# Two halved cross-attentions and the feed-forward between them in one block; the first cross-attention loaded wide

### What is the reference?

```python
qh = _split_heads(q)                       # layer 0: 16 heads of 8, keys = values = ctx (4, 77, 128)
kh, vh = _split_heads(encoder_k), _split_heads(encoder_v)
scores = jnp.einsum('bhqd,bhkd->bhqk', qh, kh) + encoder_attention_mask
weights = jax.nn.softmax(scores, axis=-1)
ctx = jnp.einsum('bhqk,bhkd->bhqd', weights, vh)
...
return jax.nn.relu(ctx @ wo_w.T + wo_b)
```

### Which lines change?

The first cross-attention gets its spread keys and values from DRAM, made by the host, batch by batch, together with x and the mask in four pieces each. The block of loading and statistics is gone: the statistics of the first two batches come ahead of the pipeline, those of the other eight tiles inside its steps, five tiles ahead. The conversions of constants stand in its last steps, and the clearing of zero rows and the later loads behind its own loads.

The two halved cross-attentions and the feed-forward become one block, `middle`, with one PSUM tensor of 8 banks; `halved_attention` holds the steps of `cross_attention_halved`, unchanged, as functions. GpSimd scales the integer weights in place in three steps of the first of the two attentions, and clears the spread arrays of the second piece by piece in its 16 steps. The products of keys and values and the first transposes of the feed-forward come ahead of the attention's last step. The units of the feed-forward run on over the batches, and the second attention's pipeline starts ahead of the last batch's residual. The code of the new functions is cut here to what differs from the old ones.

```diff
+def first_attention(nc, g, scale, gate, arrays):
...
+        AHEAD, FIRST_TILES = 5, 2 * TPB
+        def first_of(t):
+            return t // TPB + 1 if t < FIRST_TILES else 2 + t - FIRST_TILES + 1
...
+        def _(sp):
+            x_rows = arrays["x"].rearrange("(t p) d -> p t d", p=P)
+            def load_batch(b):
+                own = slice(b * TPB, (b + 1) * TPB)
+                sp.dma_start(k_bd[:, b, :, :], arrays["l0x_k"][:, b, :, :]).then_inc(k_loaded[b], 16)
+                sp.dma_start(mask[:, own, :], arrays["mask"][:, own, :]).then_inc(mask_loaded[b], 16)
+                sp.dma_start(v_bd[:, b, :, :, :], arrays["l0x_v"][:, b, :, :, :]).then_inc(v_loaded[b], 16)
+            def load_x(b):
+                own = slice(b * TPB, (b + 1) * TPB)
+                sp.dma_start(g.x[:, own, :], x_rows[:, own, :]).then_inc(x_loaded[b], 16)
+            load_x(0)
+            sp.dma_start(g.consts[:, :], arrays["consts"]).then_inc(consts_loaded, 16)
+            load_x(1)
+            load_batch(0)
+            for n, (group, *_rest) in STAY.items():
+                if group == "start":
+                    sp.dma_start(g.w[n], arrays[n]).then_inc(g.loaded[group], 16)
+            load_x(2)
+            load_x(3)
+            for b in range(1, BATCH):
+                load_batch(b)
+            sp.dma_start(pick_f[:, :], arrays["pick"]).then_inc(pick_loaded, 16)
+            sp.wait_ge(zeros_made, 3)
+            g.load_later(sp)
         @block.tensor
         def _(pe):
...
+                if k % TPB == 0 and j == 0:
+                    pe.wait_ge(k_loaded[k // TPB], 16)
...
-            def spread_values(b, r, i, more):
-                pe.wait_ge(v_spread, b + 1)
-                after(pe, v_kept, (b - 1) * 2)
-                for c in range(CHUNKS):
-                    n = P if c < CHUNKS - 1 else LAST
-                    last = nc.tensor.transpose(v_turned[r][0:n, c, :], vt_bd[:, r, c * P:c * P + n], g.ident)
-                last.then_inc(vt_moved, 1)
...
+            def first_statistics(lo, hi):
+                for t in range(lo, hi):
+                    nc.vector.bn_stats(first_bn[:, t, :], g.x[:, t, :]).then_inc(first_bn_made, 1)
+                dve.wait_ge(first_bn_made, hi)
+                for t in range(lo, hi):
+                    nc.vector.bn_aggr(first_mv[:, t, :], first_bn[:, t, :]).then_inc(first_mv_made, 1)
+            def first_variance(lo, hi):
+                dve.wait_ge(first_mv_made, hi)
+                nc.vector.tensor_tensor(g.norm[:, lo:hi, :], first_mv[:, lo:hi, :], g.zero_eps[:, None, :].to_broadcast([P, hi - lo, 2]),
+                                        ALU.add).then_inc(first_var_made, 1)
+            def centre_of(lo, hi, made):
+                dve.wait_ge(first_rstd_made, made)
+                nc.vector.scalar_tensor_tensor(centre[:, lo:hi], g.norm[:, lo:hi, 0], -1.0, g.norm[:, lo:hi, 1],
+                                               ALU.mult, ALU.mult).then_inc(centred, 1)
...
+                t = k + AHEAD
+                if FIRST_TILES <= t < TILES:
+                    if t % TPB == 0:
+                        dve.wait_ge(x_loaded[t // TPB], 16)
+                    first_statistics(t, t + 1)
+                    first_variance(t, t + 1)
+                if k == TILES:
+                    nc.vector.tensor_copy(g.ident_bf, g.ident)
+                    nc.vector.tensor_copy(g.ones_bf, g.ones)
+                    nc.vector.tensor_copy(g.in_front, g.in_front_f)
+                    dve.wait_ge(pick_loaded, 16)
+                    nc.vector.tensor_copy(g.pick, pick_f[0:3 * E2, :].rearrange("p (u m) -> p u m", m=P))
...
+            for b in range(2):
+                dve.wait_ge(x_loaded[b], 16)
+                first_statistics(b * TPB, (b + 1) * TPB)
+                if b == 0:
+                    dve.wait_ge(consts_loaded, 16)
+                first_variance(b * TPB, (b + 1) * TPB)
+                centre_of(b * TPB, (b + 1) * TPB, b + 1)
...
+    def clear_piece(self, i):
+        b, what, half = i // 4, i % 4 // 2, i % 2
+        if what == 0:
+            own = slice(half * HEADS // 2, (half + 1) * HEADS // 2)
+            self.nc.gpsimd.memset(self.k_bd[:, b, own, :], 0.0).then_inc(self.cleared, 1)
+        else:
+            own = slice(half * CHUNKS // 2, (half + 1) * CHUNKS // 2)
+            self.nc.gpsimd.memset(self.v_bd[:, b, own, :, 0:HDIM], 0.0).then_inc(self.cleared, 1)
+            self.nc.gpsimd.tensor_copy(self.v_bd[:, b, own, :, HDIM], self.g.head_of_row[:, own, :]).then_inc(self.cleared, 1)
...
+        sp.wait_ge(self.cleared, self.key_clears)
+        sp.wait_ge(self.cleared, self.clears)
...
+def halved_attention(nc, g, name, scale, gate, out_bias, weights, laid, buf, banks, sem, centred_by):
...
+def middle(nc, g, gates, laid1, made2, w1, w2, keys, values):
...
+        own_room = buf[5][:, :, :].rearrange("p s c -> p (s c)")
+        act_out, hidden = (own_room[:, i * 2 * SEQ:(i + 1) * 2 * SEQ].rearrange("p (s c) -> p s c", s=2) for i in range(2))
...
+        banks = ctx.enter_context(nc.psum_tensor("mid_banks", [P, 8, PAD], F32))
+        spare, turn, sum_t, back = (banks[:, i, :] for i in (0, 3, 6, 7))
+        ps_g, ps_u = [banks[:, i, :] for i in (1, 4)], [banks[:, i, :] for i in (2, 5)]
...
+        laid2 = Laid(nc, g, "l2x", made2, keys(k_space), values(v_space), kv_t, v_rows, w2)
+        laid2.begin(ctx)
+        laid2.key_clears = laid2.clears = 6 * BATCH
...
+        first = halved_attention(nc, g, "l1x", HDIM ** -0.5, gates[0], w["l1x_bo"], w1, laid1, buf, banks,
+                                 lambda n: semaphore(nc, ctx, "l1x_" + n), lambda t: 1)
+        second = halved_attention(nc, g, "l2x", HDIM ** -0.5, gates[2], w["l2x_bo"], w2, laid2, buf, banks,
+                                  lambda n: semaphore(nc, ctx, "l2x_" + n), lambda t: 1 if t < TILES - TPB else 2)
+        SCALE_AT = (4, 6, 8)
...
+            pe.wait_ge(g.loaded["l1x"], g.count["l1x"])
+            pe.wait_ge(laid1.made, laid1.count)
+            for k in range(-2, TILES + 1):
+                first.pe(pe, k, k % 2)
+            pe.wait_ge(g.loaded["l2x"], g.count["l2x"])
+            laid2.product(pe, 0, spare)
+            turn_next(0)
+            laid2.product(pe, 1, spare)
+            first.pe(pe, TILES + 1, (TILES + 1) % 2)
+            pe.wait_ge(scaled, 3)
+            for n in range(UNITS + 1):
+                b, i = divmod(n, N)
+                if n < UNITS:
+                    if i == 0:
+                        pe.wait_ge(x_kept, b + 1)
+                    if n == 1:
+                        pe.wait_ge(first.taken_out, TILES)
+                    after(pe, silu_made, n - 1)
+                    nc.tensor.matmul(ps_g[n % 2], wg[:, i, :], x_t[:, b % 2, :], start=True, stop=True).then_inc(gate_made, 1)
+                    after(pe, part_made, n - 1)
+                    nc.tensor.matmul(ps_u[n % 2], wu[:, i, :], x_t[:, b % 2, :], start=True, stop=True).then_inc(up_made, 1)
+                    if i == 1 and b + 1 < BATCH:
+                        turn_next(b + 1)
+                    if i == 1 and b >= 1:
+                        after(pe, x_added, b - 1)
+                        turn_back(b - 1, back)
+                if n >= 1:
+                    down(n - 1)
+                if n == N:
+                    laid2.turn(pe, spare)
+            pe.wait_ge(x_added, BATCH - 1)
+            second.pe(pe, -2, 0)
+            second.pe(pe, -1, 1)
+            pe.wait_ge(laid2.made, laid2.count)
+            second.pe(pe, 0, 0)
+            turn_back(BATCH - 1, ps_g[(UNITS - 1) % 2])
+            pe.wait_ge(x_added, BATCH)
+            for k in range(1, TILES + 2):
+                second.pe(pe, k, k % 2)
         @block.scalar
         def _(act):
...
+            act.wait_ge(g.loaded["l1x"], g.count["l1x"])
+            for k in range(-2, TILES + 1):
+                first.act(act, k, k % 2)
+            act.wait_ge(g.loaded["l2x"], g.count["l2x"])
+            laid2.keep_product(act, 0, spare)
+            keep_next(0)
+            laid2.keep_product(act, 1, spare)
+            first.act(act, TILES + 1, (TILES + 1) % 2)
+            for n in range(UNITS):
+                b, i = divmod(n, N)
+                act.wait_ge(gate_made, n + 1)
+                after(act, part_made, n - 1)
+                nc.scalar.activation(act_out[:, n % 2, :], ps_g[n % 2], ACT.Silu).then_inc(silu_made, 1)
+                if i == 0 and b >= 1:
+                    keep_delta(b - 1)
+                if i == 1 and b + 1 < BATCH:
+                    keep_next(b + 1)
+                if n == N:
+                    laid2.keep_rows(act, spare)
+            second.act(act, -2, 0)
+            keep_delta(BATCH - 1)
+            for k in range(-1, TILES + 2):
+                second.act(act, k, k % 2)
...
+            first.centre_of(dve, 0, TILES)
+            for k in range(-2, TILES + 1):
+                first.dve(dve, k, k % 2)
```

(205 more changed lines are left out.)

710 lines of the change are left out of this document (171 added, 539 removed).

### Where does the old version spend its time?

The page is one execution under the profiler, slowest core; times in us unless marked ns, Lnnn a source line. Parts: engine busy times, 40 slices in busy tenths (PEclk is TensorE's granted clock), DMA queues, the critical chain, the costliest instruction groups (busy, mean ns, idle before and its releaser), DMA issues. The chain is left out here.

```text
span 1439.4 us, 22765 instructions
## 1 busy us (share of the span) xinstructions
PE 1257.6 (87%) x7390; PEld 871.5 (61%) x7390; DVE 886.5 (62%) x1986; ACT 707.8 (49%) x1910; POOL 643.0 (45%) x704
## 2 busy tenths in 40 slices
PE   2998899999999999969958997799999860999994
PEld 2787447646646745748833786344444320999994
DVE  5676576776786776657755675667675540344444
ACT  1554457547647645737723674235445440444440
POOL 5454471682584488341231121000657565355550
PEclk9999899999999999979979898899999995999997
DMA  6940000000000000100000001000111000678867
GB/s 228 411 178 1 0 1 2 1 1 2 1 1 1 1 1 1 11 1 1 1 4 6 1 1 61 39 1 0 56 48 64 19 31 19 225 271 288 300 219 271
DMA packets 53940, 99.67 MB, mean 69 GB/s; under 512 B 20078, under 2 KB 36178, under 8 KB 53184
## 3 DMA queue, kind: packets, MB, share of 16 engines
q1 hardware_dynamic: 42816, 84.00, 16.1%
q0 software_dynamic: 8704, 13.17, 2.7%
q10 hardware_dynamic: 2304, 1.05, 0.3%
HBM read 67.06 MB, written 35.23 MB: 71 GB/s over the span
## 5 line engine op out<-in xcount | busy, mean ns | idle before, releaser
L1773 PE MATMUL moh_banks<-sb_moh_wp,moh_x_t 128*128 128x512 f32 x480 | 221.3, 603 | 3.6 <-ACT wide_space L1855 3.1
L2028 DVE TENSOR_TENSOR wide_space<-moh_banks,moh_gated 128x1024 f32<-128x1024 f32 x96 | 116.9, 1218 | 56.8 <-PE moh_banks L1773 44.7
L1773 PEld LDWEIGHTS moh_banks<-sb_moh_wp,moh_x_t 128*128 128x128 f32 x480 | 87.2, 192 | 96.8 <-issue 82.9
L1328 POOL DMA_INDIRECT buffers<-mx_rows,mx_slot_u x128 | 126.5, 988 | 41.6 <-issue 41.6
L1534 DVE TENSOR_TENSOR ex_hid<-ex_ps,ex_sil 128x480 f32<-128x480 f32 x64 | 42.1, 657 | 132.9 <-PE ex_ps L1454 105.8
L1855 ACT ACTIVATE wide_space<-moh_banks,moh_gated 128x64 f32<-128x64 f32 x384 | 83.9, 329 | 67.2 <-PE moh_banks L1773 37.8
L2018 DVE TENSOR_REDUCE moh_ntop<-moh_banks 128x1 f32<-128x512 f32 x120 | 77.1, 684 | 64.2 <-PE moh_banks L1711 63.8
L2080 POOL TENSOR_TENSOR moh_half<-moh_spread 128x640 f32<-128x640 f32 x32 | 50.3, 1583 | 134.1 <-DVE moh_spread L2010 134.1
L1864 ACT ACTIVATE moh_probs<-moh_banks,moh_ntop 128x512 f32<-128x512 f32 x120 | 81.7, 687 | 47.7 <-DVE moh_ntop L2018 47.7
L1083 ACT ACTIVATE mx_act_out<-mx_ps_g 128x512 f32<-128x512 f32 x80 | 47.8, 597 | 107.7 <-PE mx_ps_g L959 107.6
L1565 POOL DMA_INDIRECT chosen<-ex_out,ex_rows x80 | 79.1, 988 | 31.4 <-POOL ex_pad_p L1563 18.8
(11 more groups left out here) (393 smaller groups left out, 2930.4 us busy)
## 6 DMA issues: line engine op xcount, KB each, us to landing
sb_moh_wp<-in_l_experts SPq DMA_DIRECT2D x48, 576.0 KB, 6.0
ex_w<-in_l_experts SPq DMA_DIRECT2D x16, 576.0 KB, 7.2
chosen<-zero_rows SPq DMA_DIRECT2D x16, 512.0 KB, 15.4
buffers<-no_tokens SPq DMA_DIRECT2D x10, 772.0 KB, 23.7
ex_rows<-buffers SPq DMA_DIRECT2D x16, 482.5 KB, 3.8
sb_moh_wp<-chosen SPq DMA_DIRECT2D x14, 512.0 KB, 9.4
sb_moh_wp<-in_moh_wp SPq DMA_DIRECT2D x1, 3840.0 KB, 17.9
buffers<-mx_rows,mx_slot_u POOLq DMA_INDIRECT x128, 2.4
```

The costliest lines, as they stand in the source:

```text
L1328: nc.gpsimd.indirect_dma_start(g.buffers[:, :], bass.IndirectOffsetOnAxis(ap=slot_u[:, s, j, k:k + 1], axis=0), rows[:, s, j, k, :], None, ...
L1773: nc.tensor.matmul(banks[:, e, :], x_t[:, b % 2, j, :], w["moh_wp"][:, kind * ME + e, :], start=True, stop=True).then_inc(projected, 1)
L2028: nc.vector.tensor_tensor(prod[:, s, e:e + width, :].rearrange("p e (h d) -> p e h d", h=MH), banks[:, e:e + width, :].rearrange("p e (h d ...
```

### How long did it take before?

| what | value |
|---|---|
| time, median of 3 runs | 1441.49 us |
| profiled execution: its own time, its span | 1441.3 us, 1439.4 us |
| busy over the span | PE 87%, DVE 62%, ACT 49%, POOL 45% |
| 0 to 37 us (load, statistics, spreading) | PE busy 10.02 us, DVE 21.29, POOL 18.32, 230 GB/s |
| 37 to 133 us (layer 0 attention) | PE busy 94.45 us, DVE 71.63, ACT 54.02, POOL 51.46 |
| one steady tile of it, 97.00 to 103.08 us | PE busy 6.08 us, DVE 4.68, ACT 3.61, POOL 3.40 |
| 633 to 733 us (layer 1 attention) | PE busy 93.93 us, DVE 70.02, ACT 64.05, POOL 18.47 |
| 733 to 748.99 us | PE busy 3.27 us, DVE 12.65, POOL 10.85, granted clock 0.50 |
| 748.99 to 784.86 us (feed-forward) | PE busy 35.83 us, DVE 17.23, granted clock 0.96 |
| 784.86 to 793.94 us | PE busy 1.90 us, granted clock 0.75 |

### What happened to the run time?

Faster: a run takes 3.2% less time than it did.

The kernel after takes 1396.07 us (median of 4 runs, 1394.61 to 1397.22) against 1441.03 us beside it; the ratio is 0.9683, 95% interval [0.9663, 0.9703], which is 45 us less. Its profiled execution spans 1394.0 us (before 1439.4).

A forecast was written before the change was run, and what follows sets the result against it. Three stretches outside the long mixture of heads and the last two stages should pass their savings undiluted to the end; TensorE keeps the steady step. Sum: -26 + 2 - 15 + 1 - 7 + 2 = -43, so 1398 us, range 1388 to 1412.

The forecast's parts named there:

- first seam: Between first halved attention and feed-forward: scaling and clearing move under the attention, matmul about 4 us after the group, -15.
- three large terms: The savings forecast before the first scores (-26), before the feed-forward (-15) and before the second halved attention (-7).
- three small terms: Give-backs: 2 for woven statistics and colder TensorE, 1 for clears inside steps, 2 for the last residual.
- The start: Before the first score matmul: with keys and values arriving laid out, scores begin near 11 us instead of 37.17, -26.
- Two microseconds given back by statistics in eight steps and a colder TensorE: First attention's steps: the 6.08 us step stays with TensorE; woven statistics and a colder TensorE give back about 2.
- +1 for clears inside the steps: First halved attention: GpSimd clears inside its steps give back 1 us.
- The second seam: From the last sum's copy to scores, 9.08 us: pipeline head overlaps last units, -7, less 2 for the last residual.
- What was said to stay: The unit loop, 35.83 busy of 35.87 us, gains nothing; the last two stages are not part of the change.
- The strongest way to a slower kernel: Clears stretch each of 16 attention steps by 3 us, wide loads starve the first attention: 1446 us; slower 0.02.

The follow-up runs named there:

- the start alone: Only the first cross-attention of the change, the middle as before in three blocks, against the kernel before: 1414.96 us against 1441.42, ratio 0.9815.

### Why was the prediction right?

The main cause of the gain is time taken out at three places where TensorE mostly stood idle: 28.9 us ahead of the first score matmul (37.17 to 8.24 us; 9.6 of them were TensorE's own work on the spreading, the rest idle), 13.6 us at the first seam (18.17 to 4.57 us from the end of the first halved attention's last `mixed` to the feed-forward's first matmul) and 7.2 us at the second (9.08 to 1.85 us from the copy of the feed-forward's last sum to the second halved attention's first scores). With the start alone the kernel took 26.5 us less than before (ratio 0.9815); the whole change takes 45 us less (0.9683), so 19 us belong to the middle. 1398 us were forecast, 1396.07 measured.

The three large terms (48 us together) measured 49.7 and carry the forecast. That it came within 2 us is partly luck. The three small terms, 5 us given back, were not found where they had been placed, and about as much was lost to a lower granted clock in other places.

- **The start, forecast -26, measured -28.9.** The forecast let the load of a quarter of x, the constants and the first keys set the start, near 11 us. The load was quicker: the weight load of the first scores waited for the keys until 8.21 us, the matmul itself for ScalarE's copy of the turned x, which ended at 8.10, and the scores began at 8.24. In four other executions with this load and the same order of statistics they came at 8.41 to 9.68 us, and there they waited for the keys. The statistics, which the forecast left out of this sum, were as long a path as the keys in the change's execution: ScalarE's first normalisation at 6.71 us waited 4.69 us for VectorE. With the statistics of all 16 tiles ahead, the scores came 8.1 us later and the kernel took 0.9723 of before against 0.9656 for the change on the same chip: the wide load isn't the whole of it.
- **Two microseconds given back by statistics in eight steps and a colder TensorE: the step that failed in its reason.** The woven statistics cost nothing. From the first exponential to the last are 90.1 us in both kernels, though from the first scores to the last exponential VectorE is busier (77.57 us for 72.26) and DMA moves 339 GB/s for 216. TensorE sets the step of 6.08 us. The low clock did cost, but behind these steps: 3.6 us in the attention's tail, at a granted clock of 0.57 for 0.83, and 1.6 in the first part of the mixture. Neither place is fixed: when the change was executed again, the tail gave back 2.2 us, the mixture nothing and the first halved attention 2.5.
- **The first seam, forecast -15 and +1 for clears inside the steps, measured -13.6 and 0.** From the end of the attention's last large group, where the forecast began to count, the matmul starts 5.19 us later (711.52 less 706.33), where about 4 had been said: the products and transposes ahead of it run in a chain over VectorE, TensorE and ScalarE. The attention with 24 small GpSimd clears and three scalings in it takes 95.90 us to the end of that group, before 96.17. When the change was executed again, the attention took 99.3 us to the end of its last `mixed`, where the first execution took 96.9 and the kernel before 96.8, but at a granted clock of 0.91 for 0.94; a third execution with the same clears inside, again at 0.94, took the 96.8 us of before. With the scaling and the whole clears put back in the one block, the seam took 9.1 us more (and the kernel about 6); with only the scaling put back on VectorE, 0.8 us more and the same time overall. So the collision of VectorE and GpSimd was two thirds of the seam's gain, and 4.5 us were the barrier, the tail and the order of products, which were not run apart.
- **The second seam, forecast -7 and +2, measured -7.2 and 0.** With the head of the pipeline behind the last residual, the seam took 7.98 us and the kernel about 6 us more. Step 1 does wait 1.87 us for the residual (4.71 us between the first two steps' scores, 4.44 before), yet from the first scores to the next stage are 98.9 us, before 99.1: the first scores ran at the full clock (1.31 us, at the cold one 2.42), which made good about what the residual took.
- **What was said to stay did stay.** The units of the feed-forward ran at TensorE's pace before; running on over the batches brought nothing (36.1 us from its first matmul to the last sum's copy, before 35.9). The last stages took 547.6 us in both.
- **The strongest way to a slower kernel**, as the forecast named it, was that clears stretch the attention's steps by 3 us each and that the wide loads starve the first attention. Neither happened: at an equal granted clock the first halved attention took the time of before, and a steady tile of the first attention took 6.09 us at a DMA share of 0.97 and 403 GB/s.

On the collision, the Trainium skill (SBUF — State Buffer, section "SBUF: two separate sides") says that VectorE and GpSimd share a pair of SBUF ports by an exclusive lock, held for a whole instruction, and that the loser blocks fully; on VectorE's side it names operations in a mode that uses two ports, and those with two inputs in SBUF. If the scaling is such an operation, it should take as long as a clear that starts with it. The trace agrees: 0.35 us without a clear, 4.38 us beside one of 4.21 us. The same section says that engines and DMA don't contend for SBUF, and this case's steady tile agrees (6.08 us at a DMA share of 0.01, 6.09 us at 0.97).

### What carries over to other kernels?

Where an engine stands idle between two stages, look first for an operation of VectorE with a duration out of proportion to its columns, and for what GpSimd does at the same moment; here it was enough to move the long clears under a stage whose limit is TensorE. The attention that TensorE bound took in small work of the others at no cost that these runs show, so pieces of the next stage's preparation can be tried there. Before counting a difference of 2 or 3 us in one stretch as a change's doing, compare the granted clock of that stretch in several executions of the same code.

### What did the runs show of the hardware?

- A VectorE operation can last through more than one GpSimd instruction. With the clears back at the seam the scaling of 384 columns took 7.49 us, from 702.48 to 709.97: the remainder of a clear of 4.20 us and all of the next one of 4.36 us. In the kernel with the start alone, a scaling that started together with the first of the two clears ended with it (4.38 us). What decides between the two wasn't tried.
- GpSimd scales 384 int32 columns in 1.18 us, VectorE in 0.35 us, both from SBUF to SBUF.
- The granted clock of an identical stretch differs from execution to execution. The table has the tail of the first attention, the mixture of heads and the first halved attention (to the end of its last `mixed`) in one profiled execution each; "clock" is the granted clock of the stretch to its left.

| kernel | tail, us | clock | mixture, us | halved attention, us | clock |
|---|---|---|---|---|---|
| before | 10.8 | 0.83 | 489.5 | 96.8 | 0.94 |
| the change | 14.4 | 0.57 | 491.1 | 96.9 | 0.94 |
| the change again | 13.0 | 0.68 | 489.4 | 99.3 | 0.91 |
| scaling back on VectorE | 14.1 | 0.58 | 489.5 | 99.1 | 0.91 |
| all statistics ahead | 13.0 | 0.68 | 489.6 | 99.2 | 0.91 |
| the start alone | 11.4 | 0.78 | 489.6 | 98.3 | 0.92 |
| clears and scaling back at the seam | 11.0 | 0.82 | 489.5 | 96.8 | 0.94 |
| head behind the last residual | 10.9 | 0.83 | 489.6 | 96.8 | 0.94 |

The clears stand inside the halved attention in the change (both times), with the scaling on VectorE, with all statistics ahead and with the head behind the residual. Two of these five executions took 96.8 and 96.9 us, and a kernel without clears there took 98.3. So the length goes with the granted clock and not with the clears; whether the clears have a part in when the clock falls isn't shown.

The Trainium skill (TensorE: Matmul & The Clock Gate, section "What's actually happening") says that the gate follows how busy TensorE has been recently and has two levels. The trace agrees that there is a cold level (0.50, which is 1.2 GHz, in the seam from 733 to 748.99 us of the kernel before, after TensorE had paused). Why equal activity was gated differently stays open here: what differed between the executions wasn't isolated.
